# Turn 0 of a linear-attention stage: row sums on another engine, in two rooms, and weight splits in another order

## The chip, the cores and the metric

The kernel runs on the eight cores of one Trainium2 chip. Each core works alone on a quarter of one of two sequences; no core waits for another. The metric is the device time of the slowest core in microseconds (us).

## What is computed

Two transformer layers. The part that matters is the third sub-layer, a linear attention with decay, and the step ahead of it:

```python
x = x + _L0_ffn_ref(_layernorm(x), L0_ffn_kernel, L0_ffn_bias)
x = x + _L1_attn_ref(_layernorm(x), qkv_w, out_w, gate_w, norm_w)
# in _L1_attn_ref: h = 32 heads of 128
qkv = silu(hidden_states @ qkv_w.T)
scores = einsum('bhnd,bhmd->bhnm', cq, ck) * diag_decay
kv_next = kv * block_decay + einsum('bhnd,bhne->bhde', ck * k_decay, cv)
gate = sigmoid(hidden_states @ gate_w.T)
return gate * normed @ out_w.T
```

## The kernel before

A core holds its rows of x as eight tiles X of 128 rows and 512 columns. Two tiles are its own (it computes their outputs), six are prior rows that only feed keys and values. Float32 products are made from high and low halves in the reduced format of TensorE: a high half is a cast on ScalarE (ACT, `split_high`, line 1016), a low half is `raw - high`, on GpSimd (POOL, `split_low`, line 1026, written over the raw data) for weights and on VectorE (DVE, `low_z`, line 1172) for rows.

The stage runs in 16 turns of two heads. A turn multiplies, in this order, QUERY, GATE, KEY and VALUE for the own rows, then keys and values of the prior rows for three pairs of tiles (`pair_product`, line 1836). A pair takes seven half-size products in place of eight (Strassen-Winograd); these want four sums of row halves (`sum_z`) and four sums of weight quarters (`sum_weights`, line 1029, on DVE).

Turn 0 is mixed with the preparation of the rows. `TURNED` lists 14 transposes T0 to T13: two for the own tiles, then for each pair i its upper rows, lower rows, and two sum tiles (`sums12`, `sums34`). So T2 to T5 belong to pair 0, T6 to T9 to pair 1, T10 to T13 to pair 2. PE (TensorE) does T0 to T2 at the end of the stage before, T3 to T5 after QUERY, T6 to T8 after GATE, T9 to T11 after KEY, T12 and T13 after VALUE. Each transpose is followed by its high half on ACT (`high_z`, line 1167) and its low half on DVE. Three PSUM banks take turns, so T(v) waits for the low half of T(v-3) (line 1184), and a transpose of a sum tile waits for its sums (`z_summed`, line 1177).

`sum_z(i)` makes the sums of pair i from X in SBUF, four operations of 128x256 (lines 1146, 1147, 1149, 1151) on POOL, into the one room `sums` (two tiles). It waits for the normalized rows of its pair (`z_normed`) and, for i over 0, until the sum tiles of the pair before are transposed. The own normalized rows lie beside it in `own_n`, which nothing reads after T1. POOL's queue in turn 0 is: the three `sum_z`, a memset, `decay_queries`, then twelve low halves of turn 1's weights in groups of three with `add_corner` of each pair between. `splits_of(0)` gives the order of the twelve: four quarters of the key and value weights (kv 0 to 3), their four sums, four query and gate weights (qg 0 to 3). A kv low half also waits until all sums of the weights are made (line 1024). `needs` (line 1787) makes QUERY of turn 1 wait for the last qg low half.

ACT's queue in turn 0 has the activations (`take`, each change of function with a table load), the high halves of rows, the normalization of tiles (`normalize_z`) and twelve high halves of weights. DVE's loop over v (line 1720) does low_z of T3 to T13 with `sum_weights` for turn 1 behind that of T8. SP (the DMA queue) loads the kv weights of turn 1 once QUERY of turn 0 is done and its qg weights once GATE is done.

Of the kernel before, what the change touches and what calls it, by code (L numbers as in the profile page):

```python
# [20 lines left out]
ALU = mybir.AluOpType  # L21
# [8 lines left out]
OWN = TILES // SHARE  # L30
# [12 lines left out]
PAIRS = PRIOR // 2  # L43
# [1032 lines left out]
def project_and_turn(nc, core, banks, X, O, wo, w_ffn0, bias, ident_f, stats, buf):  # L1076

    U = 2 * TILES
# [6 lines left out]
    own_n, sums = buf.own_n, buf.sums  # L1085
# [12 lines left out]
    z_normed = core.sem("mid_z_normed")  # L1098
# [31 lines left out]
        nc.scalar.activation(own_n[:, s, :] if s < OWN else X[:, t, :], X[:, t, :], ACT.Identity, bias=offset,  # L1130
                             scale=rstd).then_inc(z_normed, 1)

    def sum_z(pool, i):

        s = OWN + 2 * i
        upper, lower = X[:, ROWS_ORDER[s], :], X[:, ROWS_ORDER[s + 1], :]
        first, second = slice(0, DIM // 2), slice(DIM // 2, DIM)  # L1140
        one, two = sums[:, 0, :], sums[:, 1, :]
        pool.wait_ge(z_normed, s + 2)
        if i:
            pool.wait_ge(z_turned, OWN + 4 * i)
        n = 4 * i
        nc.gpsimd.tensor_tensor(one[:, first], lower[:, first], lower[:, second], ALU.add).then_inc(z_summed, 1)
        nc.gpsimd.tensor_tensor(two[:, first], upper[:, first], lower[:, first], ALU.subtract).then_inc(z_summed, 1)
        pool.wait_ge(z_summed, n + 1)
        nc.gpsimd.tensor_tensor(one[:, second], one[:, first], upper[:, first], ALU.subtract).then_inc(z_summed, 1)
        pool.wait_ge(z_summed, n + 3)  # L1150
        nc.gpsimd.tensor_tensor(two[:, second], upper[:, second], one[:, second], ALU.subtract).then_inc(z_summed, 1)

    def places(v):

# [19 lines left out]
    def transpose_z(pe, v):  # L1174
        what, s, i = TURNED[v]
        if what in ("sums12", "sums34"):
            pe.wait_ge(z_summed, 4 * i + (3 if what == "sums12" else 4))
            src = sums[:, 0 if what == "sums12" else 1, :]
        else:
            at = s + 1 if what == "lower" else s  # L1180
            pe.wait_ge(z_normed, at + 1)
            src = own_n[:, s, :] if what == "own" else X[:, ROWS_ORDER[at], :]
        if v >= NZ:
            pe.wait_ge(z_lo, v - NZ + 1)
        for n, c in enumerate(range(HALF_KC, KC) if what == "lower" else range(KC)):
            mm = pe.transpose(ps_z[v % NZ][:, n * P:(n + 1) * P], src[:, c * P:(c + 1) * P], ident_f[:, :])
        mm.then_inc(z_turned, 1)
# [29 lines left out]
    def vector(dve):  # L1217
        def low(u):
            dve.wait_ge(hi_done, u + 1)
            if u >= 2:  # L1220
                dve.wait_ge(projected, u - 1)
            dve.tensor_tensor(yT_lo[:, u % 2, :], ps_xT[u % 2][:, :], yT_hi[:, u % 2, :], ALU.subtract
                              ).then_inc(lo_done, 1)

        def add(u):
            s = u % TILES
            t = ROWS_ORDER[s]
            dve.wait_ge(projected, u + 1)
            if u >= TILES:
                dve.wait_ge(biased, s + 1)  # L1230
            dve.tensor_tensor(X[:, t, :], X[:, t, :], ps_y[u % 2][:, :], ALU.add).then_inc(added, 1)

        def count(u):
            s = u % TILES
            dve.wait_ge(added, u + 1)
            dve.bn_stats(stats[u // TILES][:, s, :], X[:, ROWS_ORDER[s], :]).then_inc(counted, 1)

        for s in range(-1, U + 2):
            if s + 1 < U:
                low(s + 1)  # L1240
            if s - 1 in COUNTED_AT:
                groups[COUNTED_AT[s - 1]][1](dve)
            if 0 <= s - 1 < U:
                add(s - 1)
            if 0 <= s - 2 < U:
                count(s - 2)
            if s in COUNTED_AT:
                dve.wait_ge(counted, s - 1)
                groups[COUNTED_AT[s]][0](dve)
            if s == U - 1:  # L1250
                low_z(dve, 0)
                low_z(dve, 1)
            if s == U + 1:
                low_z(dve, 2)
        groups["l1", 2][1](dve)
# [41 lines left out]
def linear_attend(nc, rooms, banks, buf, X, stats, w1, decays, ffn_w, ffn_in, normalized, ident_f):  # L1297
# [132 lines left out]
            sp.dma_start(to, src).then_inc(ffn_in[1], 16)  # L1430

    def gpsimd(pool):
        for i in range(PAIRS):
            sum_z(pool, i)
        pool.wait_ge(produced, 1)
        nc.gpsimd.memset(ones[:, :], 1.0).then_inc(ones_set, 1)

        def add_squares(g):
            pool.wait_ge(squared, g + 1)
            if g == 0:  # L1440
                nc.gpsimd.tensor_copy(sq_sum[:, :], squares[:, :]).then_inc(summed, 1)
            else:
                pool.wait_ge(summed, g)
                nc.gpsimd.tensor_tensor(sq_sum[:, :], sq_sum[:, :], squares[:, :], ALU.add).then_inc(summed, 1)

        def decay_queries(g):
            pool.wait_ge(taken, OWN_AT[g, QUERY] + 1)
            pool.wait_ge(buf.decays_in[g % 2], 16 * (g // 2 + 1))
            if g:
                pool.wait_ge(attended, g)  # L1450
            nc.gpsimd.tensor_tensor(q_decayed[:, :, :], qT[:, :, :], buf.decays[:, g % 2, :, 1, :], ALU.mult
                                    ).then_inc(q_ready, 1)

        def add_corner(g, i):

            n = PAIRS * g + i
            pool.wait_ge(combined, 4 * n + 2)
            nc.gpsimd.tensor_tensor(kv[:, i, 1, 1, :], partial[:, 1, :], kept[:, n % 2, 1, :], ALU.add  # L1458
                                    ).then_inc(corner, 1)

        for g in range(TURNS):
            splits = iter(splits_of(g))

            def split(count):
                for one in itertools.islice(splits, count):
                    split_low(nc, pool, buf, one)

            if g == 0:
                decay_queries(g)
                split(3)  # L1470
                add_corner(g, 0)
                split(3)
                add_corner(g, 1)
                split(3)
                add_corner(g, 2)
                split(3)
            elif g < LAST:
                split(4)
                decay_queries(g)
                split(2)  # L1480
                if g:
                    add_squares(g - 1)
                add_corner(g, 0)
                split(3)
                add_corner(g, 1)
                split(2)
                add_corner(g, 2)
                split(3)
            else:
                add_corner(g, 0)  # L1490
                add_corner(g, 1)
                add_squares(g - 1)
                split(2)
                add_corner(g, 2)
                split(2)
                decay_queries(g)
                split(3)

    def scalar(act):
# [61 lines left out]
        for g in range(TURNS):  # L1561
            splits = iter(splits_of(g))

            def split(count):
                for one in itertools.islice(splits, count):
                    split_high(nc.scalar.copy, act, buf, one)
# [8 lines left out]
            if g == 0:  # L1575
# [9 lines left out]
                take(g, QUERY)  # L1585
                for v in (3, 4, 5):
                    high_z(act, v)
                normalize_z(act, 6)
                normalize_z(act, 7)
                take(g, GATE)  # L1590
# [7 lines left out]
                take(g, VALUE)  # L1598
                for v in (12, 13):
                    high_z(act, v)  # L1600
                split(2)
                take_pair(0, 1, 1)
                split(1)
                take_pair(1, 1, 1)
                take_pair(2, 1, 0)
            elif g < LAST:
# [39 lines left out]
    def vector(dve):  # L1646
# [72 lines left out]

        for v in range(3, len(TURNED)):  # L1720
            low_z(dve, v)
            if v == 8:
                sum_weights(dve, dve, buf, 1)
        for g in range(TURNS):
            if g < LAST:
                if g:
                    scale_keys(g - 1, PAIRS - 1)
                    keep_state(g - 1)
                if g:
                    sum_weights(dve, dve, buf, g + 1)  # L1730
                    gate(g - 1)
                    low_y(g - 1)
                combine(g, 0)
                for h in range(HP):
                    mask(g, h)
                scale_keys(g, 0)
                combine(g, 1)
                scale_keys(g, 1)
                combine(g, 2)
            else:  # L1740
                scale_keys(g - 1, PAIRS - 1)
                combine(g, 0)
                keep_state(g - 1)
                scale_keys(g, 0)
                combine(g, 1)
                gate(g - 1)
                low_y(g - 1)
                scale_keys(g, 1)
                combine(g, 2)
                scale_keys(g, 2)  # L1750
                keep_state(g)
                for h in range(HP):
                    mask(g, h)
                gate(g)
                low_y(g)
# [623 lines left out]
```

## Time and profile before

| | us |
|---|---|
| median of 3 runs (1010.91 to 1011.79) | 1011.44 |
| the profiled execution | 1009.8 |
| its span, slowest core (core 0) | 1008.3 |
| its cores | 1006.0 to 1008.3 |

| engine | busy us | share |
|---|---|---|
| PE | 953.6 | 95% |
| DVE | 566.6 | 56% |
| ACT | 533.8 | 53% |
| POOL | 481.7 | 48% |

A timeline row gives the start, the length, the engine, the line of the code, the operation, what it writes and reads, how many instructions are merged, and in brackets how long the engine stood idle before and what ended that. All times are those of one profiled execution; each core counts from its own first instruction.

### The profile page before, as it was taken

The page shows a single profiled execution, that of the slowest core. Times are in us where ns is not written, and L with a number is a line of the kernel's source. Part 1 is how long each engine was busy: PE and PEld are TensorE (multiplying, and loading weights), DVE is VectorE, ACT ScalarE, POOL GpSimd, SP SyncE. Part 2 cuts the span into 40 slices and gives each one's busy share as a digit, 9 for nine tenths or more (in the row PEclk, how much of TensorE's full clock was granted, in tenths as well). Part 3 has the DMA queues.
Part 4 walks back from the last instruction along what each step waited for, and adds up shares of the span by engine and source line. Part 5 has one row for each costly group of instructions (what it writes and reads, how often), then busy time and mean ns, then how long its engine had stood idle before and what let it go on. Part 6 is the DMA issues. An engine that isn't in the chain of part 4 may idle for free.

```text
span 1008.3 us, 17755 instructions; the slowest of 8 cores (1006.0 to 1008.3 us)
## 1 busy us (share of the span) xinstructions
PE 953.6 (95%) x6954; PEld 765.1 (76%) x6954; DVE 566.6 (56%) x954; ACT 533.8 (53%) x930; POOL 481.7 (48%) x435
## 2 busy tenths in 40 slices
PE   3969899999999899889999999999999999999998
PEld 2853344444443477889999999999999999999996
DVE  4569677777773167754445445544544544544524
ACT  4430777676678544835554554554455455455432
POOL 5430511111134442747657665765766666576440
PEclk9985799999999999999999999999999999999999
DMA  6138023113300000231342232133133213403200
GB/s 203 48 108 194 10 42 59 30 37 82 83 27 2 11 1 1 84 93 34 105 125 55 93 106 94 54 106 125 36 112 106 84 64 105 118 30 105 70 27 21
DMA packets 41385, 72.91 MB, mean 72 GB/s; under 512 B 5686, under 2 KB 10998, under 8 KB 41303
## 3 DMA queue, kind: packets, MB, share of 16 engines
q1 hardware_dynamic: 41303, 71.78, 24.9%
q8 instruction: 55, 0.90, 0.4%
q14 instruction: 27, 0.22, 0.1%
HBM read 67.11 MB, written 4.46 MB: 71 GB/s over the span
## 4 chain that ended last, share of the span: by engine, by line
PE 54%; DVE 5%; POOL 3%; ACT 2%; issue 1%; DVEq 0%; ACTq 0%
PE bank L1830 21%; PE bank L1807 13%; PE bank L1820 4%; PE bank L1918 4%; PE bank L1879 3%; POOL l_qg_lo L1026 2%; PE bank L1279 2%; PE bank L1908 1%; PE bank L1894 1%; PE bank L1905 1%; POOL l_prior_keys_values L1458 1%; PE bank L2122 1%; PE bank L1895 1%; PE bank L1906 1%; DVE l_partial_sums L1664 1%
## 5 line engine op out<-in xcount | busy, mean ns | idle before, releaser
L763 DVE TENSOR_REDUCE att_max<-bank 128x1 f32<-128x640 f32 (+7 forms) x176 | 176.2, 1027 | 48.2 <-PE bank L806 45.5
L726 ACT ACTIVATE att_exp<-bank 128x512 f32<-128x512 f32 x288 | 161.4, 598 | 60.8 <-PE bank L827 56.7
L704 POOL TENSOR_SCALAR_AFFINE_SELECT att_exp<-att_exp 128x512 f32<-128x512 f32 x64 | 41.0, 659 | 171.9 <-ACT att_exp L726 171.7
L1683 DVE TENSOR_TENSOR l_prior_keys_values<-l_prior_keys_values,l_k_scales 128x256 f32<-128x256 f32 x96 | 100.7, 1087 | 38.2 <-ACT l_prior_keys_values L1547 38.1
L803 PE MATMUL bank<-att_KT,att_QT 96*128 96x512 bf16 (+3 forms) x384 | 108.5, 364 | 11.0 <-PEq L232 7.5
L1026 POOL TENSOR_TENSOR l_qg_lo<-l_qg_raw,l_qg_hi 128x512 fp32r<-128x512 f32 x64 | 84.8, 1336 | 54.6 <-ACT l_qg_hi L1016 54.6
L827 PE MATMUL bank<-att_QT,att_KT 99*128 99x512 bf16 (+3 forms) x384 | 102.4, 334 | 8.7 <-DMA att_QT<-att_max_T 4.4
L1830 PE MATMUL bank<-l_kv_first_hi,l_rows 128*128 128x256 f32 x672 | 108.8, 284 | 0.0
L1830 PE MATMUL bank<-l_kv_second_hi,l_rows 128*128 128x256 f32 x672 | 108.0, 282 | 0.0
L1830 PEld LDWEIGHTS bank<-l_kv_first_hi,l_rows 128*128 128x128 f32 x672 | 92.0, 188 | 1.6
L1830 PEld LDWEIGHTS bank<-l_kv_second_hi,l_rows 128*128 128x128 f32 x672 | 91.4, 188 | 1.7 <-ACT l_kept_products L1531 1.1
L827 PEld LDWEIGHTS bank<-att_QT,att_KT 99*128 99x128 bf16 x384 | 31.3, 98 | 69.6 <-ACT att_exp L726 43.3
L1807 PE MATMUL bank<-l_own,l_qg_hi 128*128 128x256 f32 x512 | 76.5, 286 | 3.5 <-POOL l_qg_lo L1026 2.7
L1026 POOL TENSOR_TENSOR l_kv_first_lo<-l_kv_first_raw,l_kv_first_hi 128x512 fp32r<-128x512 f32 x36 | 45.5, 1295 | 69.2 <-DVE l_kv_first_sum_raw L1042 55.5
L845 PE MATMUL bank<-att_exp,V_columns 128*32 128x512 f32 (+3 forms) x768 | 76.6, 495 | 1.1 <-POOL att_exp L704 1.1
L803 PEld LDWEIGHTS bank<-att_KT,att_QT 96*128 96x128 bf16 x384 | 36.1, 104 | 49.2 <-DVE att_max L763 22.8
L1807 PEld LDWEIGHTS bank<-l_own,l_qg_hi 128*128 128x128 f32 x512 | 66.9, 191 | 6.2 <-POOL l_qg_lo L1026 6.2
L1538 ACT ACTIVATE l_prior_keys_values<-bank 128x256 f32<-128x256 f32 x48 | 18.4, 383 | 100.3 <-DVE l_prior_keys_values L1667 100.3
L1026 POOL TENSOR_TENSOR l_kv_second_lo<-l_kv_second_raw,l_kv_second_hi 128x512 fp32r<-128x512 f32 x32 | 40.2, 1287 | 51.2 <-DVE l_kv_second_sum_raw L1042 51.2
L1523 ACT ACT_TABLE_LOAD x32 | 41.1, 1283 | 44.5 <-PE bank L1807 44.4
L1531 ACT COPY l_kept_products<-bank 128x512 f32<-128x512 f32 x48 | 28.2, 587 | 56.7 <-PE bank L1830 56.7
L806 PE MATMUL bank<-mask_query_key,identity_bf 128*128 128x128 bf16 x256 | 58.1, 240 | 0.0
(281 smaller groups left out, 2079.8 us busy)
## 6 DMA issues: line engine op xcount, KB each, us to landing
l_qg_raw<-in_L_weights SPq DMA_DIRECT2D x64, 256.0 KB, 3.7
l_kv_first_raw<-in_L_weights SPq DMA_DIRECT2D x32, 256.0 KB, 4.3
l_decays<-in_decays SPq DMA_DIRECT2D x16, 512.0 KB, 5.7
l_out_raw<-in_L_weights SPq DMA_DIRECT2D x32, 256.0 KB, 2.9
l_kv_second_raw<-in_L_weights SPq DMA_DIRECT2D x32, 256.0 KB, 4.4
query_parts<-att_exp SPq DMA_DIRECT2D x24, 128.0 KB, 2.4
att_QT<-query_parts SPq DMA_DIRECT2D x7, 384.0 KB, 6.0
att_exp<-in_L_attn_qkv SPq DMA_DIRECT2D x7, 256.0 KB, 8.7
```

The lines of the kernel that those rows point to most:

```text
L704: nc.gpsimd.affine_select(e, e, [[0, REP], [1, P]], ALU.is_ge, zero, base=0, channel_multiplier=-1).then_inc(causal, 1)
L726: nc.scalar.activation(E[:, U % RING, j, :], score_bank(i), ACT.Exp, scale=SCALE).then_inc(e_ready, 1)
L763: dve.tensor_reduce(mx[:, g % 2, heads[0]:heads[-1] + 1, q], columns(slot, q, len(heads), step), AX_X, ALU.max).then_inc(s_read, 1)
L803: mm = pe.matmul(flat[:, to + a:to + b], QT[0:STACK, g % KEPT, j, q * P:(q + 1) * P], KT[0:STACK, g % KEPT, a:b], start=True, stop=not dia ...
L806: mm = pe.matmul(flat[:, to + b - P:to + b], ident_b[:, :], mask_s[:, :], start=False, stop=True)
L827: mm = pe.matmul(score_bank(i)[:, a:b], KT[:, g % KEPT, key * P:(key + 1) * P], QT[:, g % KEPT, j, q * P:(q + count) * P], start=True, sto ...
L845: mm = pe.matmul(ps_oT[half][WIDE * j:WIDE * (j + 1), c:c + b - a], V[:, first:first + WIDE], E[:, U % RING, j, a:b], start=(key == 0), st ...
L1026: nc.gpsimd.tensor_tensor(lo, raw, hi, ALU.subtract).then_inc(buf.split_lo, 1)
L1523: nc.scalar.activation(to, ps_ring[BANK[g, what]].rearrange(shape[0], **shape[1]), func).then_inc(taken, 1)
L1683: ins = dve.tensor_tensor(keys, keys, buf.k_scales[:, HP * g:HP * g + HP, t:t + 1].broadcast_to([P, HP, P]), ALU.mult)
L1807: mm = pe.matmul(bank[:, WIDTH * h:WIDTH * (h + 1)], own_weight(g, what, weight, c, at + P * h, P), x[:, c, :], start=(k == 0), stop=(k == ...
L1830: mm = pe.matmul(to, x[:, i, rows, P * c:P * (c + 1)], weight[:, HALF * c:HALF * (c + 1)], start=(start and k == 0), stop=(stop and k == 3 ...
```

## The change

The row sums move from POOL to DVE. The sums of pair 0 stand ahead of the last `before_root` of the stage before; those of pair 1 stand behind low_z of T4, and those of pair 2 behind low_z of T6. The sums of pair 1 go to a second room (`own_n`), so they wait only for the transposes of the own rows; pair 2 reuses `sums` and waits for T5. The sums of turn 1's weights move from behind T8's low half to behind T5's. On ACT the first two high halves of turn 1's kv weights move ahead of `normalize_z` of tiles 6 and 7. On POOL four low halves come first, ahead of `decay_queries`, and fewer come between the pairs.

```diff
+    def sums_of(i):
+        return own_n if i == 1 else sums
+
-    def sum_z(pool, i):
+    def sum_z(dve, i):
...
-        one, two = sums[:, 0, :], sums[:, 1, :]
-        pool.wait_ge(z_normed, s + 2)
+        one, two = sums_of(i)[:, 0, :], sums_of(i)[:, 1, :]
+        dve.wait_ge(z_normed, s + 2)
         if i:
-            pool.wait_ge(z_turned, OWN + 4 * i)
+            dve.wait_ge(z_turned, OWN if i == 1 else OWN + 4)
...
-        nc.gpsimd.tensor_tensor(one[:, first], lower[:, first], lower[:, second], ALU.add).then_inc(z_summed, 1)
+        dve.tensor_tensor(one[:, first], lower[:, first], lower[:, second], ALU.add).then_inc(z_summed, 1)
...
-            src = sums[:, 0 if what == "sums12" else 1, :]
+            src = sums_of(i)[:, 0 if what == "sums12" else 1, :]
...
                 count(s - 2)
+            if s == U + 1:
+                sum_z(dve, 0)
             if s in COUNTED_AT:
...
     def gpsimd(pool):
-        for i in range(PAIRS):
-            sum_z(pool, i)
         pool.wait_ge(produced, 1)
...
             if g == 0:
+                split(4)
                 decay_queries(g)
                 split(3)
                 add_corner(g, 0)
-                split(3)
+                split(2)
                 add_corner(g, 1)
-                split(3)
+                split(2)
                 add_corner(g, 2)
-                split(3)
+                split(1)
...
                 for v in (3, 4, 5):
                     high_z(act, v)
+                split(2)
                 normalize_z(act, 6)
                 normalize_z(act, 7)
                 take(g, GATE)
...
                 for v in (12, 13):
                     high_z(act, v)
-                split(2)
+                split(1)
                 take_pair(0, 1, 1)
-                split(1)
                 take_pair(1, 1, 1)
                 take_pair(2, 1, 0)
...
             low_z(dve, v)
-            if v == 8:
+            if v == 4:
+                sum_z(dve, 1)
+            if v == 5:
                 sum_weights(dve, dve, buf, 1)
+            if v == 6:
+                sum_z(dve, 2)
```

## Rows read from the trace of the kernel before

**Rows 1.** The page: busy time and share of TensorE, and its granted clock in forty slices
```profile
PE 953.6 (95%) x6954; PEld 765.1 (76%) x6954; DVE 566.6 (56%) x954; ACT 533.8 (53%) x930; POOL 481.7 (48%) x435
...
PEclk9985799999999999999999999999999999999999
```
**Rows 2.** The view of the cores: span, mean granted clock
```profile
core 0: 1008.3 us, clock 0.973
...
core 2: 1006.0 us, clock 0.976
...
core 4: 1007.8 us, clock 0.971
```
**Rows 3.** Timeline of PE, core 0: transposes T4, T5, T12, then KEY, VALUE, turn 1's QUERY
```profile
405.47 0.66 PE L1186 MATMUL bank<-identity_f,mid_sums 128*128 128x128 f32 x4 [0.48 <-POOL mid_sums L1149]
407.18 0.63 PE L1186 MATMUL bank<-identity_f,mid_sums 128*128 128x128 f32 x4 [1.06 <-DVE l_rows L1172]
...
411.49 0.72 PE L1807 MATMUL bank<-l_own,l_kv_first_hi 128*128 128x256 f32 x4
...
415.59 1.20 PE L1820 MATMUL bank<-l_kv_first_hi,l_own 128*128 128x256 f32 x8
...
420.06 1.23 PE L1186 MATMUL bank<-identity_f,mid_sums 128*128 128x128 f32 x8 [1.39 <-DVE l_rows L1172]
...
442.02 1.01 PE L1807 MATMUL bank<-l_own,l_qg_hi 128*128 128x256 f32 x4 [2.68 <-POOL l_qg_lo L1026]
```
**Rows 4.** Timeline of PE, core 0: the update behind turn 1's QUERY and GATE
```profile
449.31 1.05 PE L1879 MATMUL bank<-l_prior_keys_values 128*128 128x128 f32 x8
```
**Rows 5.** Timeline of PE, core 2: start of turn 1 and the same update
```profile
441.14 0.74 PE L1807 MATMUL bank<-l_own,l_qg_hi 128*128 128x256 f32 x4 [2.67 <-POOL l_qg_lo L1026]
...
446.90 1.05 PE L1879 MATMUL bank<-l_prior_keys_values 128*128 128x128 f32 x8
```
**Rows 6.** Stretches, core 0: PE, PEld, DVE, ACT, POOL busy, granted clock, DMA, GB/s
```profile
409.00:410.00 1.00, 1.00 (x10) 1.00 (x10) 0.93 (x3) 1.00 (x3) 1.00 (x2) 1.00 0.24 90
...
444.00:445.00 1.00, 1.00 (x7) 1.00 (x7) 0.00 (x0) 0.00 (x0) 0.00 (x0) 0.50 0.80 328
```
**Rows 7.** Timeline of ACT, core 0, from the high halves of T3 to T5 on
```profile
409.69 1.55 ACT L1130 ACTIVATE X<-X,rows_offset_mid_l,rows_rstd_mid_l 128x512 f32<-128x512 f32 x2
...
413.04 1.35 ACT L1167 CAST l_rows<-bank 128x512 fp32r<-128x512 f32 x3
```
**Rows 8.** Timeline of DVE, core 0: small sums, low halves of T3 to T5, weight sums
```profile
404.67 0.15 DVE L905 TENSOR_TENSOR rows_tmp_mid_l<-stats 128x2 f32<-128x2 f32 x1
404.74 0.69 DVE L906 TENSOR_TENSOR rows_tmp_mid_l<-stats 128x2 f32<-128x2 f32 x1
...
408.88 1.78 DVE L1172 TENSOR_TENSOR l_rows<-bank,l_rows 128x256 fp32r<-128x256 f32 x3 [0.99 <-ACT l_rows L1167]
...
415.79 1.23 DVE L1038 TENSOR_TENSOR l_kv_second_sum_raw<-l_kv_second_raw 128x512 f32<-128x512 f32 x1
...
439.89 2.35 DVE L1683 TENSOR_TENSOR l_prior_keys_values<-l_prior_keys_values,l_k_scales 128x256 f32<-128x256 f32 x2 [0.98 <-ACT l_prior_keys_values L1547]
```
**Rows 9.** Timeline of POOL, core 0: row sums and low halves
```profile
404.69 0.73 POOL L1149 TENSOR_TENSOR mid_sums<-mid_sums,X 128x256 f32<-128x256 f32 x1
...
416.43 1.19 POOL L1147 TENSOR_TENSOR mid_sums<-X 128x256 f32<-128x256 f32 x1
...
438.06 3.90 POOL L1026 TENSOR_TENSOR l_qg_lo<-l_qg_raw,l_qg_hi 128x512 fp32r<-128x512 f32 x3
```
**Rows 10.** The view of line 1683: shortest, median and longest of 96
```profile
L1683 DVE TENSOR_TENSOR l_prior_keys_values<-l_prior_keys_values,l_k_scales x96: 409/922/1528, 428.2 to 965.7; 128x256 f32<-128x256 f32 x96
```
**Rows 11.** Timeline of DVE, core 0: turn 2's weight sums, POOL idle
```profile
451.94 0.69 DVE L1040 TENSOR_TENSOR l_kv_first_sum_raw<-l_kv_first_raw,l_kv_first_sum_raw 128x512 f32<-128x512 f32 x1
452.66 0.69 DVE L1042 TENSOR_TENSOR l_kv_first_sum_raw<-l_kv_first_raw,l_kv_first_sum_raw 128x512 f32<-128x512 f32 x1
```

More of the change, by code:

```diff
@@ L1140, in sum_z @@
         first, second = slice(0, DIM // 2), slice(DIM // 2, DIM)
-        one, two = sums[:, 0, :], sums[:, 1, :]
-        pool.wait_ge(z_normed, s + 2)
+        one, two = sums_of(i)[:, 0, :], sums_of(i)[:, 1, :]
+        dve.wait_ge(z_normed, s + 2)
         if i:
-            pool.wait_ge(z_turned, OWN + 4 * i)
+            dve.wait_ge(z_turned, OWN if i == 1 else OWN + 4)
         n = 4 * i
-        nc.gpsimd.tensor_tensor(one[:, first], lower[:, first], lower[:, second], ALU.add).then_inc(z_summed, 1)
[L1147 to L1151, printed above, removed]
+        dve.tensor_tensor(one[:, first], lower[:, first], lower[:, second], ALU.add).then_inc(z_summed, 1)
+        dve.tensor_tensor(two[:, first], upper[:, first], lower[:, first], ALU.subtract).then_inc(z_summed, 1)
+        dve.wait_ge(z_summed, n + 1)
+        dve.tensor_tensor(one[:, second], one[:, first], upper[:, first], ALU.subtract).then_inc(z_summed, 1)
+        dve.wait_ge(z_summed, n + 3)
+        dve.tensor_tensor(two[:, second], upper[:, second], one[:, second], ALU.subtract).then_inc(z_summed, 1)
     def places(v):
```

## The prediction

> **What bounds the kernel now.** I read the page first, then the cores, then the timeline of PE around turn 0 and those of the engines that feed it. PE is busy 95% of the span and its clock is near full but for the start [rows 1]; so a saving counts only if PE stands idle, or runs slow, for it. The edit touches nothing before about 404 us and nothing after turn 1 has begun, so I looked for PE's gaps there [rows 3]: 0.48 us before T4 (for the POOL sums), 1.06 before T5 and 1.39 before T12 (for low halves on DVE), and 2.68 before turn 1's QUERY, for the last qg low half on POOL. That is 5.6 us of idle PE. The last gap has a sequel on some cores: on core 0 the granted clock then is 0.50 for some 3 us, the 1.2 GHz level [rows 6], and from the start of QUERY to the update takes 449.31 - 442.02 = 7.29 us [rows 3, 4]; on core 2, without the fall, 446.90 - 441.14 = 5.76 [rows 5]. A fall costs 1.5 us. The same views of the other cores show it on cores 1, 3 and 5 too, and not on 4, 6 and 7. All that the change could win is 5.6 to 7.1 us, 0.6 to 0.7%.
>
> **The prices.** One 128x256 sum takes 0.73 on POOL [rows 9]. On DVE the same shape, both inputs in SBUF, takes 0.41 at its shortest [rows 10]. Weight sums of 128x512 follow one another by 0.60 where free and by 0.72 where the second reads the first [rows 11]; for half the width I take 0.26 off each: 0.34 and 0.46. So a free `sum_z` is 0.34 + 0.34 + 0.46 + 0.42 = 1.56 us of DVE's queue.
>
> That holds only while POOL is still. On DVE, a TENSOR_TENSOR with both inputs in SBUF waits for a running POOL instruction to end: of line 1683's 96 the median is 0.92 and the longest 1.53 against 0.41 [rows 10]; a sum over just two columns lasts 0.69, until 405.43, as POOL's line 1149 ends at 405.42 [rows 8, 9]; a weight sum beside POOL's row sums takes 1.23 against 0.69 [rows 8, 11]. The two engines alternate: two line-1683 operations issued at 439.89 end at 442.24, one just behind each of two POOL ends [rows 8, 9], while POOL's three low halves take 3.90, 1.30 each. Low halves of rows read PSUM and do not wait. The Trainium skill says the same in its page SBUF — State Buffer, section Who interferes with whom: a DVE instruction with two SBUF inputs contends with a GpSimd one that reads SBUF, and the second to issue is blocked for the whole instruction; these rows agree, and by that rule as by the rows the sums below lose most of their gain.
>
> **Turn 0 step by step**, core 0. *Pair 0's sums.* DVE is free at 404.17, POOL idle: T4's sums are ready at 405.29 (before 405.42), but `before_root` and T2's low half follow 1.56 later, minus the 1.3 that their own waits for POOL cost now (three of them 0.55, 0.69, 0.58 against 0.16). T4 0.1 sooner, T5 at 407.34 in place of 407.18: +0.16.
>
> *ACT.* The kv weights have landed when DMA falls still before 410 [rows 6], so the two high halves moved up don't wait, but hold ACT 1.04: normalization of tiles 6 and 7 moves from 409.69 to 410.90, GATE's table load to 412.46, the high half of T6 from 413.04 to 414.25 [rows 7]. ACT is packed there, so this is paid in full.
>
> *Pair 1's sums and T8.* Low halves of T3 and T4 stand until 410.14 (408.88 +1.78 holds three now, +0.17) [rows 8]. Then `sum_z(1)` to 411.62 with POOL idle, low half of T5 until 412.31. T8 waits for that low half: PE reaches it at 411.2, starts at 412.35. New gap 1.15; KEY starts at 412.7, 1.2 late against 411.49 [rows 3].
>
> *Weight sums.* 412.22 to 414.83 on DVE, free of POOL (2.61; before 4.1, to 419.31). Low half of T6: its high half ends 414.81, so 414.83 to 415.43.
>
> *Pair 2's sums.* This is where the change costs. Once the weight sums are done POOL starts its four kv low halves at 414.98, each 1.3, without a pause until after 420 (the high halves are there, at 411 and 416.6). `sum_z(2)` is issued at 415.43 and is behind one POOL end each time: 416.3, 417.6, 418.9, 420.2, each plus 0.4, so it holds DVE until 420.5 in place of 417.0: 5.0 against 1.56. Behind it in DVE's queue stand the low halves of T7 (to 420.9), T8 (to 421.5), T9. PE transposes T9 at 415.7 to 416.1, then T10 waits for T7's low half: 4.8 us, and T11 for T8's. VALUE starts at 421.75 in place of 415.59: +6.16.
>
> *After VALUE.* The gap of 1.39 before T12 is gone, since T9's low half is long done. Pair 0 starts 6.16 - 1.39 = 4.8 late.
>
> *Turn 1's start.* POOL has one qg low half left behind the last corner in place of three, so it ends 2.6 sooner relative to PE and the gap is 0.1 to 0.3: -2.5. The qg weights and their high halves (the last in pair 2's `take_pair`) are in time. `decay_queries`, now behind four low halves, feeds only turn 1's attention, 30 us on.
>
> *Sum:* +4.8 - 2.5 = +2.3 us with the clock as it is. The clock falls after 2.68 us idle on half the cores; after 4.8 I expect it on nearly all. A core that has a fall now and one then gains +2.3 (core 0: 1010.6), a core without now (core 4: 1007.8 [rows 2]) +3.8 (1011.6). The slowest core then goes from 1008.3 to 1011.6, +3.3; with no fall at all to 1010.1, +1.8. I take +2.8. The profiled execution is 1.5 above its span and the median 1.6 above that; a difference carries over: 1011.44 + 2.8 = 1014.2.
>
> **Bounds** of what no row shows. How many of the four operations are blocked: none to four, 0 to 3.4 us. Idle PE before the fall of the clock: 0 to two falls, 0 to 3.0. The ACT delay: 0 if ACT has slack (then T10's high half and the rest are 1 us sooner, which helps nothing while DVE is late) to 1.2.
>
> **Rivals.** *Not slower: the sums are not blocked.* Then `sum_z(2)` ends at 416.99, T10 starts at 417.45, T11 at 418.1, VALUE 2.7 late, pair 0 1.3 late, turn 1 1.2 sooner, and the clock doesn't fall at turn 1: core 0 -2.7, core 4 -1.2, slowest 1006.6, -1.7: 1009.7. For it: 0.41 against 0.73, and the small sum of line 905, which gets through in 0.15 between two POOL instructions [rows 8]. It decides if fewer than one operation meets a POOL instruction. Against: rows 10, where over half of 96 are blocked. The Trainium skill's GPSIMD Engine Reference, section 4.1 Engine selection, puts elementwise work on the VectorE, GpSimd being about twice as slow for two inputs; the rows' 0.73 against 0.41 agree, and a reader of that rule alone would expect this outcome.
>
> *One wait only:* DVE keeps its turn through operations that stand ready one behind another, as line 905 did behind 904 [rows 8]. `sum_z(2)` waits 0.9 once: 1009.7 + 0.9 = 1010.6. Against: lines 1037 and 1038 stood ready too, and the second took 1.23.
>
> *Worse:* the idle stretches at T8 and T10 keep the clock low for two spells, or the row sums are blocked for 1.3 to 1.5 each: another 1.5 to 2.5, about 1016.3.
>
> **How the numbers follow.** My forecast 0.50; not blocked 0.22; one wait 0.20; worse 0.08. Differences within 0.2% (2.0 us) can't be told from none here: same is 1009.4 to 1013.5. The forecast case spreads from +1.8 to +3.5 and gives 0.40 slower, 0.10 same; not blocked gives 0.13 faster, 0.09 same; one wait 0.04 faster, 0.16 same; worse 0.08 slower. Faster 0.17, same 0.35, slower 0.48. The range reaches down through the fast cases to 1008.8 and up to 1016.5. The forecast case alone: 1013.2 to 1015.
>
> **What the profile after would show.** Right: line 1146 to 1151 on DVE, the first two sets near 0.42 each, the third four at 1.0 to 1.4 with POOL's line 1026 running beside; PE idle 4 to 5 us before T10 and about 1.2 before T8, released by DVE line 1172; none before T12; turn 1's QUERY 0 to 0.3 behind the update; the granted clock at half for some 3 us after T10. Wrong: the third set at 0.42, or T10 within 1.5 us of T9. If POOL's first low half starts well after the weight sums, or low half T7 is early, the forecast falls.

## The result and the profile after

The changed kernel takes 1014.71 us (median of 6 runs, 1014.26 to 1015.77) against 1011.39 of the kernel before beside it (6 runs): ratio 1.0032, interval 1.0016 to 1.0048. It is slower by 3.3 us; forecast were 2.8.

First the page of the changed kernel, slowest core (core 3), then its view of the cores. They answer to [rows 1] and [rows 2].

```profile
span 1013.5 us, 17755 instructions; the slowest of 8 cores (1008.1 to 1013.5 us)
...
PE 956.5 (94%) x6954; PEld 767.2 (76%) x6954; DVE 569.6 (56%) x966; ACT 534.2 (53%) x930; POOL 472.0 (47%) x423
...
PEclk9985799999999899899999999999999999999999
```

```profile
core 0: 1008.1 us, clock 0.974
...
core 3: 1013.5 us, clock 0.971
core 4: 1010.5 us, clock 0.972
```

Twelve instructions have gone from POOL to DVE, as they should. PE is not busier with work (the same 6954 matmuls). Against [rows 1] its clock row has two new 8s. The one from 329 to 355 us lies ahead of everything that the edit touches, and cores 4 to 7 of the kernel before have it too; the one from 405 to 431 us is where to look. The timeline of PE there, core 3, answers to [rows 3] and [rows 4]:

```profile
406.37 0.38 PE L1191 MATMUL bank<-identity_f,X 128*128 128x128 f32 x2
406.97 0.66 PE L1191 MATMUL bank<-identity_f,mid_sums 128*128 128x128 f32 x4 [0.22 <-DVE mid_sums L1154]
408.92 0.63 PE L1191 MATMUL bank<-identity_f,mid_sums 128*128 128x128 f32 x4 [1.29 <-DVE l_rows L1177]
...
414.02 0.63 PE L1191 MATMUL bank<-identity_f,mid_own_n 128*128 128x128 f32 x4 [0.98 <-DVE l_rows L1177]
...
418.06 0.63 PE L1191 MATMUL bank<-identity_f,mid_own_n 128*128 128x128 f32 x4 [0.56 <-DVE l_rows L1177]
424.03 1.51 PE L1191 MATMUL bank<-identity_f,X 128*128 128x128 f32 x6 [5.35 <-DVE l_rows L1177]
425.20 2.06 PE L1830 MATMUL bank<-l_kv_first_hi,l_own 128*128 128x256 f32 x8
...
429.52 1.03 PE L1191 MATMUL bank<-identity_f,mid_sums 128*128 128x128 f32 x8
430.31 0.72 PE L1840 MATMUL bank<-l_kv_first_hi,l_rows 128*128 128x256 f32 x4
...
447.55 1.05 PE L1889 MATMUL bank<-l_prior_keys_values 128*128 128x128 f32 x8
448.66 0.74 PE L1817 MATMUL bank<-l_own,l_qg_hi 128*128 128x256 f32 x4
...
455.23 0.72 PE L1817 MATMUL bank<-l_own,l_kv_second_hi 128*128 128x256 f32 x4
```

In order these are T3, T4, T5, T8, T9, T10 with T11, VALUE, T12 with T13, pair 0, the last update of turn 0, turn 1's QUERY and turn 1's KEY. The gap before T10 is 5.35 us (4.26 to 5.35 over the cores), put down to DVE's line 1177, here the low half of T7. The gaps before T12 (1.39 before) and turn 1's QUERY (2.68 before) are gone. What DVE did while PE waited, core 3:

```profile
413.19 0.68 DVE L1177 TENSOR_TENSOR l_rows<-bank,l_rows 128x512 fp32r<-128x512 f32 x1
...
415.71 0.69 DVE L1042 TENSOR_TENSOR l_kv_second_sum_raw<-l_kv_second_raw,l_kv_second_sum_raw 128x512 f32<-128x512 f32 x1
417.22 0.69 DVE L1177 TENSOR_TENSOR l_rows<-bank,l_rows 128x512 fp32r<-128x512 f32 x1 [0.82 <-ACT l_rows L1172]
417.83 1.51 DVE L1151 TENSOR_TENSOR mid_sums<-X 128x256 f32<-128x256 f32 x1
419.26 1.48 DVE L1152 TENSOR_TENSOR mid_sums<-X 128x256 f32<-128x256 f32 x1
420.67 1.48 DVE L1154 TENSOR_TENSOR mid_sums<-mid_sums,X 128x256 f32<-128x256 f32 x1
422.18 1.37 DVE L1156 TENSOR_TENSOR mid_sums<-X,mid_sums 128x256 f32<-128x256 f32 x1
423.47 1.61 DVE L1177 TENSOR_TENSOR l_rows<-bank,l_rows 128x256 fp32r<-128x256 f32 x3
```

and POOL beside it, and ACT's wait for the weights:

```profile
416.54 5.32 POOL L1026 TENSOR_TENSOR l_kv_second_lo<-l_kv_second_raw,l_kv_second_hi 128x512 fp32r<-128x512 f32 x4 [9.85 <-DVE l_kv_second_sum_raw L1042]
421.82 1.44 POOL L1456 TENSOR_TENSOR l_q_decayed<-l_qT,l_decays 128x512 f32<-128x512 f32 x1
```

```profile
412.23 1.14 ACT L1016 CAST l_kv_second_hi<-l_kv_second_raw 128x512 fp32r<-128x512 f32 x2 [0.66 <-DMA l_kv_second_raw<-in_L_weights]
```

The four sums of pair 2 take 1.37 to 1.51 us each, with POOL busy without a break from 416.54, released by the last weight sum; the same four lines for pairs 0 and 1 take 0.41 to 0.43. Taken one by one, POOL's instructions on core 3 end at 419.05, 420.46, 421.86 and 423.26, and the sums at 419.34, 420.74, 422.15 and 423.55: each 0.3 behind one POOL end.

Core 3 is the longest case. On every core the second to fourth sums take 1.48 to 1.50, 1.48 and 1.37, but the first takes 0.41 to 1.51, by where in a POOL instruction it falls. On core 4 it starts 0.01 ahead of POOL's second low half and is free, and that low half takes 1.54:

```profile
415.34 0.41 DVE L1151 TENSOR_TENSOR mid_sums<-X 128x256 f32<-128x256 f32 x1
415.67 1.50 DVE L1152 TENSOR_TENSOR mid_sums<-X 128x256 f32<-128x256 f32 x1
```

```profile
415.35 1.54 POOL L1026 TENSOR_TENSOR l_kv_second_lo<-l_kv_second_raw,l_kv_second_hi 128x512 fp32r<-128x512 f32 x1
```

On all eight cores the gap before T10 is the length of this first sum plus 3.83 to 3.85 us.

The stretches of core 3 show the clock that PE then has; columns as in [rows 6]:

```profile
420.00:422.00 2.00, 0.00 (x0) 0.00 (x0) 2.00 (x2) 1.36 (x3) 2.00 (x3) 0.88 0.00 0
422.00:424.00 2.00, 0.00 (x0) 0.00 (x0) 1.97 (x4) 0.00 (x0) 1.27 (x1) 0.50 0.00 0
...
426.00:428.00 2.00, 2.00 (x11) 2.00 (x11) 0.80 (x2) 1.05 (x3) 1.39 (x2) 0.50 0.02 4
```

It falls to the 1.2 GHz level while PE stands idle, and VALUE takes 429.52 - 425.20 = 4.32 us; at the full clock it takes 2.92 (e1 and e5 below). Over the cores of the changed kernel it takes 4.25 to 4.95.

**A measure for the experiments.** From the start of T3 to the start of turn 1's KEY is the stretch that all of this lies in; the cores run it alike. On core 3 it is 455.23 - 406.37 = 48.86 us; over the cores of the changed kernel 47.6 to 49.0, of the kernel before 43.8 (no fall of the clock at turn 1) to 45.5 (with a fall; on core 3 too). In some executions, in the first and the last set of experiments in most, a few cores ran at a lower clock throughout and the time was 1.5% or more longer; below, times and medians are those of executions with all cores at full clock, stretches those of cores at full clock, while the ratios count some of the others too and so have wide intervals.

### The profile page after: what moved, and what is told of

Same layout as the page of the kernel before. It is cut to its first block, busy times and chain, and to the rows that moved or that the text cites. A ratio compares the mean times of both kernels' runs of the same rounds, so it can differ in the third digit from the quotient of the medians.

```text
span 1013.5 us, 17755 instructions; the slowest of 8 cores (1008.1 to 1013.5 us)
## 1 busy us (share of the span) xinstructions
PE 956.5 (94%) x6954; PEld 767.2 (76%) x6954; DVE 569.6 (56%) x966; ACT 534.2 (53%) x930; POOL 472.0 (47%) x423
## 4 chain that ended last, share of the span: by engine, by line
PE 56%; DVE 4%; POOL 3%; ACT 2%; issue 1%; DMA 0%; SPq 0%; DVEq 0%; ACTq 0%
PE bank L1840 21%; PE bank L1817 13%; PE bank L1830 5%; PE bank L1928 4%; PE bank L1889 3%; PE bank L1286 2%; POOL l_qg_lo L1026 2%; PE bank L1918 1%; PE bank L1904 1%; PE bank L1915 1%; POOL l_prior_keys_values L1463 1%; PE bank L2132 1%; PE bank L1905 1%; PE bank L1916 1%; DVE l_partial_sums L1670 1%
## 5 line engine op out<-in xcount | busy, mean ns | idle before, releaser
L1689 DVE TENSOR_TENSOR l_prior_keys_values<-l_prior_keys_values,l_k_scales 128x256 f32<-128x256 f32 x96 | 97.0, 1048 | 38.4 <-ACT l_prior_keys_values L1553 38.3
L1529 ACT ACT_TABLE_LOAD x32 | 41.1, 1283 | 44.5 <-PE bank L1817 44.5
```

The lines of the kernel that those rows point to most:

```text
L1529: nc.scalar.activation(to, ps_ring[BANK[g, what]].rearrange(shape[0], **shape[1]), func).then_inc(taken, 1)
L1689: ins = dve.tensor_tensor(keys, keys, buf.k_scales[:, HP * g:HP * g + HP, t:t + 1].broadcast_to([P, HP, P]), ALU.mult)
```

## The experiments

The theory: DVE's two-input sums of pair 2 are held up, up to one POOL instruction each, by the low halves of turn 1's weights, which the earlier weight sums release; PE waits behind them at T10, and its clock falls.

**e1 and e8, POOL held back.** POOL waits until pair 2's sums are made.

```diff
+    def hold(pool):
+        pool.wait_ge(z_summed, 4 * PAIRS)
...
             if g == 0:
+                hold(pool)
                 split(4)
                 decay_queries(g)
```

> The changed kernel, with POOL waiting until the row sums of pair 2 are made before it begins the low halves of turn 1's weights; nothing on DVE, ACT or PE is moved. Theory (the four sums of pair 2 are blocked on DVE by POOL's low halves): each of the four takes 0.42 us in place of 1.4 to 1.5, PE's gap before T10 falls from 4.4 to 5.3 us to about 1.4, the granted clock stays at full in turn 0, and the time falls below that of the kernel before by 1 to 2.5 us, about 1009.7. Rival (the low halves of T7 and T8 are late because DVE and ACT have more queued ahead of them, POOL or not): the gap before T10 stays over 3 us and the time above 1013.

Measured on core 4: T9, T10, VALUE, T12, pair 0:

```profile
417.68 0.63 PE L1191 MATMUL bank<-identity_f,mid_own_n 128*128 128x128 f32 x4 [0.57 <-DVE l_rows L1177]
419.48 1.01 PE L1191 MATMUL bank<-identity_f,X 128*128 128x128 f32 x6 [1.17 <-DVE l_rows L1177]
420.24 1.19 PE L1834 MATMUL bank<-l_kv_first_hi,l_own 128*128 128x256 f32 x8
...
423.16 1.04 PE L1191 MATMUL bank<-identity_f,mid_sums 128*128 128x128 f32 x8
423.95 0.72 PE L1844 MATMUL bank<-l_kv_first_hi,l_rows 128*128 128x256 f32 x4
```

```profile
417.45 0.42 DVE L1151 TENSOR_TENSOR mid_sums<-X 128x256 f32<-128x256 f32 x1
417.78 0.42 DVE L1152 TENSOR_TENSOR mid_sums<-X 128x256 f32<-128x256 f32 x1
418.12 0.42 DVE L1154 TENSOR_TENSOR mid_sums<-mid_sums,X 128x256 f32<-128x256 f32 x1
418.57 0.42 DVE L1156 TENSOR_TENSOR mid_sums<-X,mid_sums 128x256 f32<-128x256 f32 x1
```

One wait on POOL, nothing else, and the four sums are back at 0.42, and the gap before T10 is 1.17 on every core. On seven cores VALUE takes 2.92 and the stretch is 42.1 to 43.3 us. On core 6 the expectation of a full clock failed: behind gaps of 0.51 before T9 and 1.17 before T10 the clock fell, VALUE took 4.24, and the stretch is 44.3.

```profile
417.00:418.00 1.00, 1.00 (x7) 1.00 (x7) 1.00 (x2) 1.00 (x3) 1.00 (x2) 0.50 0.06 16
```

One execution took 1008.62. The same kernel once more:

> The kernel of e1 once more, for its time, since on the first chip nearly every run was disturbed. Blocking theory: 1 to 2.5 us under the kernel before; T3 to turn 1's KEY 42 to 43.3 us as in e1's trace. Rival: at or above the kernel before.

The ratio, 0.9994 (0.9965 to 1.0024), does not decide by itself whether it beats the kernel before. Its seven executions do: 1007.98 to 1010.24, median 1009.46, against 1010.40 to 1012.78, median 1011.32, for the 24 of the kernel before that stand beside e5 to e8. The stretch is 42.5 to 43.5 on all cores, 5 to 6 us shorter than in the changed kernel, and the clock fell on none. That the queue of DVE is long, blocked or not, is refuted as the cause: it is the same queue.

**e2, pair 2's row sums ahead of the weight sums.**

```diff
             if v == 5:
+                sum_z(dve, 2)
                 sum_weights(dve, dve, buf, 1)
-            if v == 6:
-                sum_z(dve, 2)
```

> The changed kernel, with the row sums of pair 2 made ahead of turn 1's weight sums on DVE, so that POOL has nothing to do while they run. Blocking theory: the sums take 0.42 us each, the low half of T6 comes 1.6 to 2 us later (new gap of 1.5 to 2 us before T9), the gap before T10 falls below 1 us, VALUE starts 2.5 to 3.5 us later than in the kernel before, and the time is 1009 to 1011. Rival (queue length on DVE is the cause, the same eight operations stand ahead of T7's low half): still 1013 or more.

Ratio 0.9912 (0.9817 to 1.0006), too wide to use; three executions took 1009.25, 1009.48 and 1011.27, four of the kernel before beside them 1010.62 to 1012.68. On cores 2 to 5 the sums take 0.42, the gap before T9 is 1.4 to 2.0 and there is none over 0.15 before T10; the stretch is 42.3 to 42.8. The same as e1 by another way: who comes first decides, not how much is queued.

**e4, ACT's order of the kernel before.**

```diff
                 for v in (3, 4, 5):
                     high_z(act, v)
-                split(2)
                 normalize_z(act, 6)
...
                 for v in (12, 13):
                     high_z(act, v)
-                split(1)
+                split(2)
                 take_pair(0, 1, 1)
+                split(1)
```

> The changed kernel with the ACT order of the kernel before (the first two high halves of turn 1's kv weights behind those of T6 to T8 again). Blocking theory: DVE is late, not ACT; POOL's first low half can start only some 0.2 to 0.5 us later, pair 2's sums are still blocked, the gap before T10 stays at 4 to 5 us, and the time is within 1 us of the changed kernel (1013.7 to 1014.7). Rival (the 1.04 us more on ACT, and its wait for the weights' DMA, are what cost): over 1.5 us faster than the changed kernel, 1013 or less.

A miss, and the most instructive one. On cores 0, 1, 6 and 7 the gap before T10 fell to 3.03 to 3.06 us, T9 and turn 1's QUERY have none, and the stretch is 45.3 to 46.6; two executions took 1012.16 and 1012.17. That is the time that the rival had named, 1013 or less, but it came about in another way. DVE and POOL of core 0:

```profile
416.58 1.37 DVE L1151 TENSOR_TENSOR mid_sums<-X 128x256 f32<-128x256 f32 x1
417.87 1.48 DVE L1152 TENSOR_TENSOR mid_sums<-X 128x256 f32<-128x256 f32 x1
419.28 0.41 DVE L1154 TENSOR_TENSOR mid_sums<-mid_sums,X 128x256 f32<-128x256 f32 x1
419.72 0.42 DVE L1156 TENSOR_TENSOR mid_sums<-X,mid_sums 128x256 f32<-128x256 f32 x1
```

```profile
416.39 2.69 POOL L1026 TENSOR_TENSOR l_kv_second_lo<-l_kv_second_raw,l_kv_second_hi 128x512 fp32r<-128x512 f32 x2 [10.05 <-ACT l_kv_second_hi L1016]
```

Two high halves come later now, so POOL runs two low halves (416.39 to 419.08) and then stands still; two sums are blocked and two are not. So there are three doses: no blocked sum, a gap of 1.17 (e1); two, 3.0 to 3.1 (e4); three, 4.26, and with the first one held wholly, 5.35 (cores 4 and 3 of the changed kernel). About 1 us each. So ACT's order matters twice: the high half of T6 comes sooner (no gap before T9), and it decides how much work POOL has while the sums are made. I had not counted, ahead of the run, how many low halves would find their high half.

**e3 and e5, idle matmuls in the gap.** The sums stay blocked; PE is kept at work ahead of T10.

```diff
+        if v == 10:
+            pe.wait_ge(added, U)
+            keep_busy(pe, ps_y[0], ident_f, FILL)
         if v >= NZ:
             pe.wait_ge(z_lo, v - NZ + 1)
```

> The changed kernel, with 44 idle 128x128 matmuls on PE in the gap before T10 (into a bank that nobody reads then; the sums stay blocked). What it separates is the part of the clock: theory (idle PE lets the clock fall to half for VALUE): the clock stays at full, VALUE takes 2.9 us in place of 4.25, and the time is 1.2 to 1.8 us below the changed kernel, 1013.2. Rival (the clock falls for another reason, or its fall costs nothing): the same time as the changed kernel, 1014.7.

FILL = 44 was far too long: 88 passes, 9.99 us, some 5 more than the gap; two executions took 1017.6 and 1019.78. That was a miss in the size of one matmul, and the times say nothing on the clock; VALUE, 2.91 to 2.93 on six cores, does. With 18:

> The changed kernel with 18 idle matmuls of two passes each ahead of T10 in place of 44: e3's took 9.99 us for 88 passes, 0.114 each, so 36 passes take 4.1 us and stay inside the gap of 4.3 to 5.3. Theory (idle PE lets the clock fall, and the fall costs on VALUE and the transposes around it): the granted clock stays at full from T9 to pair 0, T10 starts when it starts in the changed kernel, VALUE takes 2.9 us in place of 4.2, and the stretch from T3 to turn 1's KEY is 1.3 to 1.8 us shorter than in the changed kernel (47.6 to 49.0), so 46 to 47.4; time 1013.2. Rival (the fall costs nothing, or comes anyway): 47.6 or more.

Core 0:

```profile
414.16 4.18 PE L63 MATMUL bank<-identity_f 128*128 128x128 f32 x36
419.09 1.10 PE L1197 MATMUL bank<-identity_f,X 128*128 128x128 f32 x6 [0.75 <-DVE l_rows L1180]
419.95 1.20 PE L1836 MATMUL bank<-l_kv_first_hi,l_own 128*128 128x256 f32 x8
...
422.87 1.04 PE L1197 MATMUL bank<-identity_f,mid_sums 128*128 128x128 f32 x8
```

T10 starts 16.41 us behind T3 (402.68), in the changed kernel 16.49 on core 0; the fill delays nothing. VALUE takes 2.92. The stretch is 45.9 on six cores and 47.1 on two (with gaps of 1.2 and 1.3 left before T10). In both kernels T10 starts 16.4 to 16.6 us behind T3 on some cores and 17.6 to 17.7 on the others; like against like, 45.9 stands against 47.6 to 48.3 and 47.1 against 48.9 to 49.0, so the fall of the clock costs 1.7 to 2.4 us. The median is 1013.53, against 1011.32; ratio to the kernel before 1.0023 (0.9988 to 1.0057).

**e7, the other half of the change alone.** The row sums stay on POOL in one room; weight sums, ACT and POOL's groups as in the change.

> The kernel before with only the other half of the change: weight sums behind T5's low half, ACT's two high halves ahead of the normalization of tiles 6 and 7, POOL's low halves regrouped (4, 3, 2, 2, 1); the row sums stay on POOL in one room. Theory (the moved row sums are the harm, the regrouping the gain): a gap of about 1 us before T9 from ACT's order, none before T12 over 0.5, the 2.68 us gap ahead of turn 1's QUERY falls under 0.3; T3 to turn 1's KEY 41 to 43 us; time 1.5 to 3 us under the kernel before. Rival (beginning the weights sooner is itself the harm): above the time of the kernel before.

Ratio 0.9982 (0.9973 to 0.9992), median 1009.41 against 1011.32. The gap ahead of turn 1's QUERY is gone, the stretch 42.9 to 44.5; the two longest, on cores 3 and 6, have a fall of the clock behind gaps of 2.09 and 2.37 before T9. POOL's sums of pair 2 come ahead of its low halves in one queue and take 0.72 to 0.75 each; DVE's weight sums run while POOL stands idle, 0.68 and 0.69 each for the last two on core 4. Two things I had too low: the gap before T9 is 1.3 to 2.4, and there is one of 0.7 to 1.3 at pair 1's first product, for ACT's `kept` copy. So the reordering of the weights is a gain of 2 us with the old row sums, and the moved row sums, in the places that the change gives them, turn it into a loss of 3. What the second room is worth by itself no run shows.

**e6, all row sums on DVE, ahead of all that POOL can do.**

```diff
             if v == 4:
                 sum_z(dve, 1)
             if v == 5:
-                sum_weights(dve, dve, buf, 1)
-            if v == 6:
                 sum_z(dve, 2)
+            if v == 8:
+                sum_weights(dve, dve, buf, 1)
```

and ACT as in e4.

> All row sums on DVE as in the changed kernel, but pair 2's directly behind T5's low half, the weight sums behind T8's low half as in the kernel before, and ACT's order of the kernel before; POOL's new order stays. POOL can begin only when the weight sums are done, after every row sum. Blocking theory: all twelve row sums at 0.42 us, a gap of 1 us before T8 stays, none over 0.5 before T9 to T12, none over 0.3 ahead of turn 1, the clock stays full; from T3 to turn 1's KEY 41 to 42 us against 43.8 to 45.5 before; time 1.5 to 3 us under the kernel before. Rival (row sums on DVE cost by their length in its queue, wherever they stand): a gap of 2 us or more before T9 to T12 and no gain.

Ratio 0.9976 (0.9966 to 0.9985), median 1008.61 against 1011.32; the stretch is 41.8 to 41.9 on all eight cores. T8's gap of 0.98 is there as expected, T9 to T12 have none. Not expected: 0.93 to 1.00 at pair 1's first product, here on core 6:

```profile
432.10 0.74 PE L1840 MATMUL bank<-l_kv_first_hi,l_rows 128*128 128x256 f32 x4 [0.95 <-ACT l_kept_products L1537]
```

POOL reaches pair 0's corner only behind three low halves (429.39 on core 6), ACT's last activation of pair 0 waits for that corner, and the copy for pair 1 stands behind it.

**e9, two more moves.**

```diff
+        sum_z(dve, 1)
         for v in range(3, len(TURNED)):
             low_z(dve, v)
-            if v == 4:
-                sum_z(dve, 1)
...
                 decay_queries(g)
-                split(3)
+                split(2)
                 add_corner(g, 0)
-                split(2)
+                split(3)
```

> e6 with two more moves: pair 1's row sums ahead of T3's low half, where DVE stood idle for 1.00 us waiting for ACT, and POOL's second group two low halves in place of three, so that the corner of pair 0 is not behind the third. Theory (the gap of 0.98 before T8 is those sums ahead of T5's low half, and e6's gap of 0.95 in pair 1 is the late corner): both gaps fall under 0.3, the stretch from T3 to turn 1's KEY goes from 41.8 to 39.9 to 40.3 us, and the time lies 3.5 to 5 us under the kernel before, about 1007. Rival (T8 waits for ACT, or the corner for something else): the gaps stay and the stretch is 41.5 or more.

Both gaps went (0.18 to 0.22 left at pair 1, none at T8); the stretch is 40.5 to 40.6 on all cores, 0.3 longer than the longest expected; from the start of VALUE to T12 it takes 3.08 to 3.10 against 2.92. Three executions took 1006.50, 1006.64 and 1006.81, seven of the kernel before beside them 1011.42 to 1012.66; ratio 0.9888, with a wide interval of 0.9795 to 0.9981. This is the fastest version, about 5 us under the kernel before.

**e10, the changed kernel once more.**

> The changed kernel once more on the chip of e9, as its measure: 2 to 4 us over the kernel before, T3 to turn 1's KEY 47.6 to 49.0 us, clock at half for VALUE on every core. If the loss were one chip's or one run's chance, it would lie within 1 us of the kernel before.

The stretch is 47.4 to 48.9. The ratio, 0.9959 (0.9901 to 1.0017), is too wide to decide anything; eight executions took 1013.20 to 1015.48, and seven of the kernel before 1011.42 to 1012.66. The trace and these times repeat the loss.

A sum counts as blocked when it takes over 1.3 us; in the changed kernel, e5 and e10 three always are, and the first one wholly, in part or not at all.

| kernel | blocked sums of pair 2 | gap before T10, us | fall of the clock | T3 to turn 1's KEY, us |
|---|---|---|---|---|
| before | on POOL | none | 4 of 8 cores, at turn 1 | 43.8 to 45.5 |
| changed, and e10 | 3 to 4 | 4.3 to 5.4 | all cores | 47.4 to 49.0 |
| e4, ACT's old order | 2 | 3.0 to 3.1 | 4 of 4 cores | 45.3 to 46.6 |
| e5, gap filled | 3 to 4 | filled | none | 45.9 to 47.1 |
| e1 and e8, POOL held | 0 | 1.17 | 1 of 16 cores | 42.1 to 44.3 |
| e2, row sums first | 0 | none | none of 4 cores | 42.3 to 42.8 |
| e7, row sums on POOL | on POOL | none | 2 of 8 cores | 42.9 to 44.5 |
| e6, rows, then weights | 0 | none | none | 41.8 to 41.9 |
| e9, pair 1's sums sooner too | 0 | none | none | 40.5 to 40.6 |

## Why the prediction came out as it did

Time and direction were met: 1014.2 forecast, 1014.71 measured, inside 1008.8 to 1016.5. The mechanism that it put the loss on is the one that the runs show; one step failed, and the nearness of the number owes something to luck. By its steps:

- *Pair 0's sums.* T4 0.25 sooner (gap 0.22 against 0.48), T5 as before: on core 0 2.58 behind T3 against 2.57. The forecast had T5 0.16 later. The small sums of `before_root`, free of POOL now, paid for the four sums: 0.15 each.
- *Pair 1's sums and T8.* Forecast a gap of 1.15, measured 0.98. e9 shows its cause: with the sums ahead of T3's low half it is gone.
- *ACT.* Here a step failed. The prediction read on core 0 that the kv weights land in time and let the two high halves start without a wait. In the changed kernel ACT waited for them on six of the eight cores, 0.40 to 1.22 us, on core 0 too (0.40). The row was one core's in one execution: on it DMA falls still some half a microsecond before ACT gets there, and the waits now differ among the cores by more than that. The prediction also put T6's low half 0.2 us ahead of T9; that holds on cores 1 and 7, where ACT did not wait, and on the six others there is a gap of 0.3 to 1.2 before T9, with DVE waiting for ACT (0.82 on core 3). T10 takes these delays by whole POOL instructions: where ACT waited 0.62 or less it starts 16.4 to 16.6 us behind T3, where it waited 0.66 or more (cores 2, 3 and 5) 17.7.
- *Pair 2's sums.* The mechanism is shown by e1, e2 and e4. The prediction had all four held, for 5.0 us; from the first sum to the low half of T7 it is 4.56 to 5.64 over the cores. Two of its terms were off, against each other: on seven cores the first sum is held less than on core 3, or not at all, and a POOL instruction between two sums lasts 1.44 to 1.45, not 1.3, for the sum beside it holds it too. The gap before T10, 4.8 forecast, is 4.3 to 5.4.
- *After VALUE and turn 1's start.* The gap before T12 went, and that before QUERY fell to 0.05 or 0.06 on every core (0.1 to 0.3 forecast), as worked out; e7 shows that this gain is there without the rest.
- *Clock.* Forecast a fall on nearly every core for 1.5 us; it came on all eight, and e5 puts it at 1.7 to 2.4: the transposes T10 and T11 are slowed as well as VALUE.
- *Sum.* For a core without a fall before, +3.8 forecast; core 4's stretch went from 43.8 to 48.1, +4.3. For core 3, with a fall before, +2.3 forecast and 48.86 - 45.5 = +3.3 measured. Over the eight cores it is from 0.2 under to 1.2 over, the most on the three where T10 came late. The +2.8 itself is no sum: it was taken between +1.8, with no fall, and +3.3, with falls, and the falls came.
- *The slowest core.* In the profiled executions it went from 1008.3 to 1013.5, +5.2 against +3.3 at most. Core 3 itself went up by 5.5: 3.3 in the stretch, 2.1 ahead of it (T3 starts at 406.37 in place of 404.25), nothing behind it. Cores 1, 2, 3 and 7, which have the 8 from 329 to 355 us, start T3 at 405.5 to 406.6, the four others at 403.2 to 403.9. This earlier fall of the clock comes on some cores of either kernel; it is no part of the change, and the forecast had no term for it. So two profiled executions say less of the time than the medians, which differ by 3.3.

Of the rivals, *not blocked* and *one wait only* are refuted by the DVE rows: at least three of the four sums are held on every core. The first of them is what e1 and e8 made of the kernel, and its price was about right: -1.7 us forecast, 1009.46 against 1011.32 measured. The sums are not held where POOL is idle, and there the rule of speed holds, 0.42 on DVE against 0.73 on POOL. The Trainium skill, in SBUF — State Buffer, section Who interferes with whom, states that a DVE instruction with two SBUF inputs contends with a GpSimd instruction that reads SBUF. The traces agree with it, at 1.48 us beside POOL against 0.42 without.

## What to carry to other kernels

Before elementwise work with two SBUF inputs goes from POOL to DVE, look at what POOL will do in that moment, above all if the same edit gives POOL its work sooner: each such DVE instruction that starts beside a running POOL instruction then lasts until that one ends. Put all of them ahead of the event that releases POOL, or hold POOL back by one wait. Ask also what stands behind them in the queue and who waits for that: against e1, the sums cost DVE 3.1 to 4.2 us more, PE's gap grew by as much, and the clock took about 2 more. And read a margin on all cores before it is called free.

## What the runs showed of the hardware beyond that

Beside a stream of POOL instructions, DVE's two-input operations and POOL's take turns, one for one, though DVE's stand ready one behind another: a 128x256 sum of 0.42 lasts 1.37 to 1.50, and POOL's 128x512 instructions, which follow one another by 1.25 in e1, follow by 1.41 here. A sum that starts just ahead of a POOL instruction is free and holds that one instead (0.41 and 1.54 on core 4).

On core 3 of the changed kernel the granted clock reads 1.00 until 421, 0.75 in the next us, then 0.50 until 428 and 1.00 again from 429: PE, at work again from 424.03, ran its first 4 us at the lower level. In e4 core 0 had a gap of 3.03 before T10 and the clock was at 0.50 from 422 to 424 too. Shorter gaps brought a fall on some cores and not on others: 2.68 on four of eight (the kernel before), 2.09 and 2.37 on two cores of e7 but not 2.00 on a third, and 1.17 on one of the sixteen cores of e1 and e8. The length of the last gap alone does not tell whether the clock falls, and what else does stays open. Kept at work with idle matmuls (e5), PE had its full clock on every core, also behind the waits of up to 1.28 that were left.
